# A perceiver block on one core: another order at the head and at expert 2, and products of TensorE that nothing reads

### Which function is being tuned?

```python
x = x + cross_attention(layernorm(x), ctx_768)   # 16 heads, 1601 context tokens of 384, softmax
x = x + linear_attention(layernorm(x))           # elu(t) + 1 as feature map, denominators of sums over keys
logits = x @ Wg.T                                # 8 experts, the best 2 of each token
topw, sel = top_k(logits, 2)
cw = sum(one_hot(sel, 8) * softmax(topw)[..., None], axis=-2)
y = einsum("bsd,eod->bseo", x, We) + be          # every expert for every token
x = x + einsum("bseo,bse->bso", y, cw)
```

### What was edited?

The small bias loads go ahead of the key weights and the context, and VectorE scales the biases before it makes the low halves of the query weights. The low halves of all three parts of the first context batch are made by VectorE; before, it made one and GpSimd two. In the expert part ScalarE makes the high half of expert 2 ahead of the copy of the turned combine weights, and TensorE turns these weights one expert product earlier. TensorE also gets products that nothing reads: two behind the transposes of each of the first three tiles and one behind the fourth, four ahead of the probabilities times values of the last pair but one, four ahead of the first key-value product, and six ahead of the last transposes of the attention output.

```diff
@@ tail_tensor
+            spin(banks[:, 0, :], 4)
             pe.wait_ge(ring_free, N0_LAST + n_final - 2)
             kv(0)
 
+            spin(banks[:, 0, :], 6)
             pe.wait_ge(ring_free, N0_LAST + n_final)
             pe.wait_ge(o_ok, B * NP)
...
             second_expert(2)
-            second_expert(3)
             pe.wait_ge(cw_ok, 1)
             pe.wait_ge(acc_ok, 1)
             nc.tensor.transpose(banks[:, ODD, 0:P], cwp.rearrange("p t e -> p (t e)"), ident).then_inc(cwt_full, 1)
+            second_expert(3)
             second_expert(0)
@@ tail_scalar
+            def expert_high(j, p):
+
+                i = NW + 2 + p
+                act.wait_ge(moe_full, j * 8 + (4 * p + 4))
+                act.wait_ge(st_in[i % 2], j * 16 + 16 * (i // 2 + 1))
+                nc.scalar.mul(slot_of(i)[0], stages[i % 2], WS).then_inc(hi2_ok, 1)
+
+            expert_high(0, 0)
             act.wait_ge(cwt_full, 1)
             nc.scalar.copy(cwt, banks[:, ODD, 0:P]).then_inc(cwt_ok, 1)
-            with act.Fori(0, (E - 2) // 2) as j:
+            expert_high(0, 1)
+            with act.Fori(1, (E - 2) // 2) as j:
                 for p in range(2):
...
+                    expert_high(j, p)
@@ sync
-            sp.dma_start(wk_raw, wk).then_inc(wk_in, 16)
-            for k in range(KC):
-                sp.dma_start(raw[:, k, :], ctxt[0, :, k, :]).then_inc(raw_in[k], 16)
             sp.dma_start(braw[:, 0, :], bq).then_inc(small_in, 16)
             sp.dma_start(braw[:, 1, :], bk).then_inc(small_in, 16)
             sp.dma_start(braw[:, 2, :], bq2).then_inc(small_in, 16)
             sp.dma_start(bvr[:], bvp).then_inc(small_in, 16)
+            sp.dma_start(wk_raw, wk).then_inc(wk_in, 16)
+            for k in range(KC):
+                sp.dma_start(raw[:, k, :], ctxt[0, :, k, :]).then_inc(raw_in[k], 16)
             sp.dma_start(wv_raw, wv).then_inc(wv_in, 16)
@@ gpsimd
-            for k in range(1, KC):
-                split_lo(pool, k, 0, k + 1)
@@ tensor
+        def spin(bank, n):
+
+            for _ in range(n):
+                nc.tensor.matmul(bank, q3[0:96, (B - 1) % 2, 0:2, :].rearrange("p h q -> p (h q)"),
+                                 q3[0:96, (B - 1) % 2, 0:8, :].rearrange("p h q -> p (h q)"), start=True, stop=True)
...
                     mm = nc.tensor.transpose(ring[:, t, k * P:(k + 1) * P], xn[:, t, k * P:(k + 1) * P], ident)
                 mm.then_inc(ring_full, 1)
+                for _ in range(2 if t < TT - 1 else 1):
+                    nc.tensor.matmul(scores[:, 0, 0:2 * P], ident, cst[:, 0:2 * P], start=True, stop=True)
...
                         elif job[0] == "pv":
+                            if final and g == NP - 2:
+                                spin(ring[:, n % RING, :], 4)
@@ vector
+            dve.wait_ge(small_in, 16 * 4)
+            nc.vector.tensor_scalar(bvs[:], bvr[:], WS, None, ALU.mult)
+            nc.vector.tensor_scalar(bqk[:], braw[:, 0:2, :], WS, None, ALU.mult).then_inc(bias_ok, 1)
             for k in range(KD):
                 first_low(dve, wq_raw[:, k], (w_mem[:, 0, k], w_mem[:, 1, k]), k)
             first_low(dve, wk_raw, (wkv_hi[:, 0], wkv_lo[:, 0]), KD)
-            dve.wait_ge(small_in, 16 * 4)
-            nc.vector.tensor_scalar(bvs[:], bvr[:], WS, None, ALU.mult)
-            nc.vector.tensor_scalar(bqk[:], braw[:, 0:2, :], WS, None, ALU.mult).then_inc(bias_ok, 1)
-            dve.wait_ge(ctx_hi_ok, 1)
-            nc.vector.tensor_tensor(ctx_lo[:, 0, 0, :], raw[:, 0, :], ctx_hi[:, 0, 0, :], ALU.subtract).then_inc(ctx_lo_first, 1)
+            for k in range(KC):
+                dve.wait_ge(ctx_hi_ok, k + 1)
+                nc.vector.tensor_tensor(ctx_lo[:, 0, k, :], raw[:, k, :], ctx_hi[:, 0, k, :],
+                                        ALU.subtract).then_inc(ctx_lo_ok if k else ctx_lo_first, 1)
```

### Where does the old version spend its time?

The page is one execution under the profiler, slowest core; times in us unless marked ns, Lnnn a source line. Parts: engine busy times, 40 slices in busy tenths (PEclk is TensorE's granted clock), DMA queues, the critical chain, the costliest instruction groups (busy, mean ns, idle before and its releaser), DMA issues.

```text
span 730.2 us, 17972 instructions
## 1 busy us (share of the span) xinstructions
PE 700.3 (96%) x7465; PEld 530.2 (73%) x7465; DVE 551.7 (76%) x901; ACT 477.8 (65%) x731; POOL 316.9 (43%) x119
## 2 busy tenths in 40 slices
PE   5899999999999999999999999989998799999998
PEld 2587888888888888888888888878775556653443
DVE  6757878778787887878788877869888867856552
ACT  5437868877887888788789778878857733112120
POOL 2307545755763574467347536833323344100000
PEclk9999999999999999999999999999999979999999
DMA  8432373436237344723643473554443121103301
GB/s 318 168 75 70 81 236 89 110 87 205 69 79 217 88 106 90 213 70 77 207 96 82 89 228 71 130 138 128 127 127 78 51 72 58 59 1 116 108 7 57
DMA packets 41182, 81.76 MB, mean 112 GB/s; under 512 B 21616, under 2 KB 21744, under 8 KB 39440
## 3 DMA queue, kind: packets, MB, share of 16 engines
q1 hardware_dynamic: 41104, 80.66, 40.0%
HBM read 38.38 MB, written 1.05 MB: 54 GB/s over the span
## 4 chain that ended last, share of the span: by engine, by line
PE 80%; DVE 8%; SPq 5%; DMA 3%; issue 3%; ACT 2%; POOL 0%; ACTq 0%; DVEq 0%; POOLq 0%
PE banks L329 64%; PE banks L1108 6%; PE banks L1131 5%; SPq L363 2%; DMA bvr<-in_bvp 1%; DMA kv_mem<-kst 1%; DVE probs L1422 1%; DVE tile_mx L1410 1%; SPq L352 1%; PE banks L1116 1%; DVE kv_mem L1403 1%; PE banks L546 1%; PE banks L1121 1%; PE banks L529 1%; PE banks L466 1%
## 5 line engine op out<-in xcount | busy, mean ns | idle before, releaser
L1043 POOL TENSOR_TENSOR pp<-probs,pp 124x1664 f16<-124x1664 f32 x63 | 210.8, 3346 | 266.1 <-ACT pp L1280 266.1
L329 PE MATMUL banks<-wkv_hi,ctx_hi 128*124 128x256 f16 (+1 forms) x624 | 171.8, 275 | 0.0
L329 PE MATMUL banks<-wkv_hi,ctx_lo 128*124 128x256 f16 (+1 forms) x624 | 170.1, 273 | 0.0
L329 PE MATMUL banks<-wkv_lo,ctx_hi 128*124 128x256 f16 (+1 forms) x624 | 170.1, 273 | 0.0
L1410 DVE TENSOR_REDUCE tile_mx<-banks 124x128 f32<-124x1664 f32 x64 | 121.0, 1890 | 50.0 <-PE banks L1108 50.0
L329 PE MATMUL banks<-ctx_hi,wkv_hi 128*128 128x403 f16 x384 | 128.6, 335 | 2.6 <-DVE q_all L1499 2.6
L329 PE MATMUL banks<-ctx_hi,wkv_lo 128*128 128x403 f16 x384 | 128.4, 334 | 0.0
L329 PE MATMUL banks<-ctx_lo,wkv_hi 128*128 128x403 f16 x384 | 128.4, 334 | 0.0
L1422 DVE TENSOR_TENSOR probs<-banks,mx_row 124x1664 f32<-124x1664 f32 x63 | 118.3, 1878 | 2.2 <-ACT mx_row L1271 1.6
L1284 ACT ACTIVATE probs<-probs 124x1664 f32<-124x1664 f32 x63 | 100.3, 1591 | 18.9 <-DVE probs L1422 18.7
L1280 ACT CAST pp<-probs 124x1664 f16<-124x1664 f32 x63 | 99.4, 1577 | 0.0
(11 more groups left out here) (172 smaller groups left out, 1035.4 us busy)
## 6 DMA issues: line engine op xcount, KB each, us to landing
ctx_raw<-in_ctxt SPq DMA_DIRECT2D x24, 806.0 KB, 6.5
kv_mem<-kst SPq DMA_DIRECT2D x192, 100.8 KB, 2.2
kv_mem<-zt_hi SPq DMA_DIRECT2D x128, 100.8 KB, 2.2
ctx_raw<-in_we SPq DMA_DIRECT2D x8, 1024.0 KB, 4.9
kv_mem<-zt_lo SPq DMA_DIRECT2D x64, 100.8 KB, 2.2
q<-q_all SPq DMA_DIRECT2D x96, 16.0 KB, 1.9
xs<-in_x SPq DMA_DIRECT2D x4, 256.0 KB, 4.4
kv_mem<-in_wq SPq DMA_DIRECT2D x4, 256.0 KB, 6.0
```

Source lines behind the costliest of these rows:

```text
L329: mm = nc.tensor.matmul(dst, (lh, ll)[a], (rh, rl)[b], start=first and i == 0, stop=last and i == n - 1)
L1043: nc.gpsimd.tensor_tensor(p_lo, pair_of(n), p_hi, ALU.subtract).then_inc(p_lo_ok, 1)
```

### What were the times without the change?

| what | value |
|---|---|
| median of 3 runs | 733.84 us (732.37 to 733.92) |
| profiled execution | 732.31 us, span 730.2 us |
| PE busy | 700.3 us, 96% of the span |
| DVE busy | 551.7 us, 76% |
| ACT busy | 477.8 us, 65% |
| POOL busy | 316.9 us, 43% |
| mean granted clock of TensorE | 0.992 |

### What did the forecast say?

TensorE has no gaps over most of the span, so its start, its clock behind the last pairs and one late wait count. Savings 2.7 + 3.3 + 1.3 = 7.3 us give 726.5 us, range 723.5 to 730.0.

### What happened to the run time?

New time over old: 0.9892, so faster.

The changed kernel takes 725.39 us (median of 5 runs, 724.53 to 726.32) against 733.63 us (732.37 to 733.92), a ratio of 0.9892 with a 95% interval of 0.9879 to 0.9905: 8.2 us less. The profiled execution took 724.53 us with a span of 722.4 us, 7.8 us less than the span before. TensorE is busy for as long as before (699.9 and 700.3 us): the products that nothing reads add to it about what the higher clock takes off.

A forecast was written before the change was run, and what follows sets the result against it.

The forecast's parts named there:

- The clock behind the last pairs: Behind the last pairs, where the granted clock was 0.50 from 584 to 588 us: 3.3 us saved together.
- the output products: Behind the last pairs: the 24 output products take 5.4 us instead of 7.62, 2.2 us less.
- the jobs ahead of them: Transposes and kv products before the output products: about another 1.1 us saved.
- The rival in the forecast: Clock falls all the same; half-clock spins delay transposes and last pairs beyond VectorE's gain: about 736 us; chance of slower 0.03.
- The expert part: One 1.6 us wait for VectorE's bias sums; earlier transpose and high half of expert 2 remove about 1.3 us.
- The head: Start of the kernel, up to the first projection at 27.23 us: 2.7 us saved and kept.
- VectorE alone: At the head, VectorE makes all three ctx_lo thirds, estimated 1.8 us each, ending near 23 to 24 us.
- the early clock: At the head, spins start TensorE's clock sooner: up to 1.6 us on the first sixteen query products.
- the delay: At the head, seven spin products delay later tiles' transposes by 1 to 2 us, eating most of the clock's gain.

### Why was the prediction right, and where a step of it was wrong?

The main cause of the measured gain of 8.2 us is the clock behind the last pairs. In the kernel before, TensorE idled there between short jobs and the granted clock fell to 0.50; the 24 output products took 7.62 us. With fourteen products that nothing reads in these waits it stayed at 1.00 and the output products took 5.35 us. The stretch from the first key-value products of the linear attention to the end of the output products was 10.33 us in the changed kernel and 14.04 us before, a difference of 3.71 us. Put alone into the kernel before, the fourteen products made the kernel 4.4 us faster (728.66 us, ratio 0.994) and the stretch took 10.33 us. With these products alone taken out of the changed kernel it was 3.4 us slower (728.38 us), with the clock at 0.50 again; of the loss in its profiled execution 2.47 us lay in that stretch and 1.67 us in a fall of the clock in mid-kernel.

- **The clock behind the last pairs, forecast 3.3 us: right.** Of it 2.2 us were for the output products and about 1.1 us for the jobs ahead of them. Measured were 7.62 - 5.35 = 2.27 us and 3.71 - 2.27 = 1.44 us. The unread products cost next to nothing, since they fill waits: the last transposes of the attention output began with no visible wait, 2.57 us behind the first key-value products, where they had waited 1.3 us for ScalarE and begun 2.60 us behind them. The rival in the forecast, that the clock falls all the same, is refuted by the 1.00 in every window from 576 to 588 us.
- **The expert part, forecast 1.3 us: right in kind, a quarter too small.** The profile moved by 1.74 us there, the whole wait of 1.6 us for VectorE's bias sums and a little more. With the old order put back alone the wait was there again at 1.57 us; the kernel took 2.0 us more by ratios (726.34 us), but the two intervals overlap.
- **The head, forecast 2.7 us: the order paid as foreseen, the unread products there did not.** VectorE alone was to make the three low halves in about 1.8 us each, ending near 23 to 24 us; the early clock was to be worth up to 1.6 us, most of it eaten by a delay of the transposes of 1 to 2 us. The figures for VectorE were good where the order stood alone: the three took 5.33 us together and ended at 23.51 us, and with the head's order and no unread product anywhere the first projection started at 24.31 instead of 27.23 us and the kernel took 2.9 us less (730.64 us). The term that was mis-sized is the delay. The seven products at the head began at the low rate: in the changed kernel the first two took 1.91 us, the third two 1.03 us. The copies of the four turned tiles ended at 14.91 instead of 12.47 us, 2.44 us later (0.27 us of it because the constants landed later), and VectorE's low halves of the query weights began 2.58 us later. The query products gave back 5.22 - 3.63 = 1.59 us, so they ended 0.85 us later than before, and the low halves ended at 25.09 us and not by 24. So the first projection gained 1.33 us and not 2.7. Without the seven products the changed kernel's first projection started at 24.92 instead of 25.90 us and it took 722.99 us; its interval overlaps with that of the changed kernel, and 0.5 us of the 0.98 may be the constants, which landed that much earlier. Put into the old head beside the fourteen others, they made the first projection start 1.2 us later (28.98 against 27.77 us). That kernel took 2.9 us more by ratios (731.64 against 728.66 us), but its profile also holds a fall of the clock in mid-kernel that cost 1.65 us. So the seven products cost more than they gave; the size, about 1 to 1.6 us by the starts of the first projection, is known only roughly.
- **What made up for it, in part by luck.** In the profiles the three stages moved by 1.33 + 3.71 + 1.74 = 6.78 us where 7.3 were forecast: the head was 1.4 us too high, and the other two terms, 0.85 us too low together, made up for some of it. The profiles also differ by 1.9 us in TensorE's waits for stacked keys, 4.8 us before and 2.9 after, which the sum didn't hold, and by some 1.1 us the other way in the last output store. The key waits don't belong to the change: with the old head they were 4.0 us in one kernel and 2.9 us in another, with the new head 2.9 to 3.7. They vary from execution to execution, and so do the issues of these loads, with a median of 0.59 us and single ones up to 2.07 us in the kernel before. The effects of single edits by ratios (3.4 to 4.4 us for the fourteen products, 2.0 us for the order at expert 2, 2.9 us for the head's order, and 1.3 to 2.9 us lost by the seven products) add up to 5.4 to 8.0 us; each of them also holds such differences between executions.

TensorE's clock by rows: the Trainium skill, "TensorE: Matmul & The Clock Gate", section "What's actually happening", says that "the default state is throttled, and activity releases the throttle". This agrees with 5.22 us for the first sixteen query products and 3.62 us for the next in the kernel before.

VectorE's order by rows: one low half took 4.89 us while GpSimd made the other two, and three took 5.33 us with GpSimd silent. The small bias operation of 1.87 us was slow beside GpSimd too: it began at 19.68 us and ended at 21.55, as GpSimd's first low half did (begun at 18.28 us, 3.24 us long, ended at 21.52), and with GpSimd silent it took 0.16 us. With the old head and only the fourteen products the two ended together again, at 22.09 and 22.06 us. This fits an operation that waited for GpSimd, so what the new order took away is, besides the wait for the bias load, most likely waiting of VectorE for GpSimd. The Trainium skill, "SBUF — State Buffer", section "SBUF: two separate sides", says that a VectorE operation with two SBUF inputs and a GpSimd operation that reads SBUF share a pair of ports, that whichever starts first has it for the whole instruction, and that the other blocks. This agrees with the kernel that had the old head and the seven products, where VectorE's operation took 1.83 us and GpSimd's two, begun at the same moment, 8.14 us instead of 6.45.

### What carries over to other kernels?

Before filling a wait with products that nothing reads, look at what stands next on TensorE: where the wait was for another engine and lasted as long as the filling, it was free here and held the clock for the work behind it; where the next job was ready or nearly so, and the products still ran at the low rate, the filling cost more than the clock gave. Where two engines share a job at a start, try it on one alone: three operations of VectorE took 0.4 us more than one beside GpSimd. A gain that is a sum of several edits is best measured one edit at a time, since here one part of the change worked against the rest.

### What was not expected of the hardware?

The granted clock also falls in mid-kernel, in some executions only. In the profiled execution of the changed kernel without the products behind the last pairs, TensorE waited 2.6 us for stacked keys, and then came these windows:

```profile
486.00:488.00 2.00, 2.00 (x24) 2.00 (x20) 1.64 (x1) 0.00 (x0) 2.00 (x1) 0.71 0.47 108
488.00:490.00 2.00, 2.00 (x10) 1.62 (x9) 0.25 (x1) 0.38 (x1) 0.06 (x1) 0.50 0.02 3
490.00:492.00 2.00, 2.00 (x13) 1.22 (x12) 1.32 (x6) 0.43 (x3) 0.00 (x0) 0.93 0.00 0
```

Counted from that wait, all pairs behind it came 1.67 us later than in the changed kernel. With the head's order alone this happened twice, after waits of 1.8 and 1.9 us, and once, after a wait of 2.0 us, in the old kernel with all twenty-one unread products, while the kernel before kept 1.00 after a wait of 2.8 us at the same place. The mean granted clock of single runs may show it too: the changed kernel's two runs at 1.000 took 724.53 and 725.39 us, its three at 0.998 took 724.82, 726.32 and 726.16. Why one wait lowers the clock and a longer one doesn't, these runs don't tell.

The low rate at the head is not fixed either. With no unread product, the first sixteen query products took 5.59 us in one kernel and 3.63 us in another with the same head, whose sixteen transposes had run without a gap when the constants came 1.25 us later (8.56 against 7.31 us). That the missing gaps made the difference is likely and not shown. The Trainium skill, "TensorE: Matmul & The Clock Gate", section "What's actually happening", calls the number of slow products at a start run-variable, and these two traces agree.
